# The sum of the output stage formed in PSUM on top of x, and the set-up spread over the first projection

**Profile.** How to read it: one execution, slowest core, us unless ns; L and a number is a source line. 1 busy time by engine, 2 the same in 40 slices (tenths; PEclk the granted TensorE clock), 3 DMA queues, 4 the chain that set the end, 5 groups by cost and what they waited for, 6 DMA issues and landing times.

```text
span 4841.9 us, 39775 instructions
## 1 busy us (share of the span) xinstructions
PE 3802.2 (79%) x12644; PEld 1643.9 (34%) x12644; DVE 3324.7 (69%) x4760; ACT 1750.5 (36%) x2430; POOL 400.0 (8%) x428
## 2 busy tenths in 40 slices
PE   3346649987889749987889848988798949997887
PEld 2004413322444313332444413333344413432222
DVE  2344439987767638987767746989677726897665
ACT  1453227775111027776111025778011104571000
POOL 0000000001211000000212000000211100002221
PEclk9668879998999879998999978999899979998888
DMA  5883378887989868878888867878888853357888
GB/s 170 320 321 115 90 247 275 267 284 274 334 319 339 304 222 298 281 275 279 325 316 320 335 210 277 288 251 313 296 319 329 328 181 108 111 203 280 334 340 334
DMA packets 361453, 1308.72 MB, mean 270 GB/s; under 512 B 36646, under 2 KB 71462, under 8 KB 295710
## 3 DMA queue, kind: packets, MB, share of 16 engines
q1 hardware_dynamic: 226078, 869.92, 52.4%
q10 hardware_dynamic: 135168, 436.26, 23.9%
HBM read 840.47 MB, written 465.58 MB: 270 GB/s over the span
## 4 chain that ended last, share of the span: by engine, by line
PE 51%; DMA 14%; DVE 10%; issue 8%; ACT 5%; ACTq 1%; POOL 1%; SPq 0%; DVEq 0%; POOLq 0%
PE bank L692 11%; PE bank L660 9%; PE bank L623 7%; DMA Y<-proj_d 5%; DMA Z<-gate_d 5%; PE bank L695 4%; PE bank L641 4%; PE bank L644 3%; DVE ring L1266 3%; PE bank L547 3%; PE bank L579 2%; PE bank L587 2%; PE bank L569 2%; DMA Z<-pool_d 2%; PE bank L560 2%
## 5 line engine op out<-in xcount | busy, mean ns | idle before, releaser
L692 PE MATMUL bank<-Z,wup 128*128 128x512 f32 x2048 | 998.8, 630 | 153.1 <-DVE ring L1266 63.4
L1266 DVE TENSOR_TENSOR ring<-ring,bank 128x1024 f32<-128x1024 f32 x512 | 601.6, 1216 | 402.7 <-PE bank L695 391.2
L623 PE MATMUL bank<-Z,wpool 128*128 128x512 f32 x1024 | 506.5, 618 | 155.0 <-issue 104.3
L692 PEld LDWEIGHTS bank<-Z,wup 128*128 128x128 f32 x2048 | 399.6, 201 | 648.2 <-issue 500.4
L714 ACT ACTIVATE Z<-ring 128x2048 bf16<-128x2048 f32 x256 | 487.8, 1905 | 208.7 <-ACT Z L721 79.2
L547 PE MATMUL bank<-ring,wproj 128*32 128x512 f32 x2048 | 307.2, 727 | 222.1 <-DMA ring<-in_x 162.8
L996 DVE TENSOR_TENSOR Z<-ring 128x1024 f32<-128x1024 f32 x256 | 312.3, 1220 | 241.8 <-DMA ring<-in_x 239.6
L660 PE MATMUL bank<-Y,taps 128*128 128x512 f32 x1040 | 473.4, 597 | 4.3 <-ACT Y L837 4.3
L918 POOL TENSOR_TENSOR Y<-Y,Z 128x512 f32<-128x512 f32 x128 | 162.1, 1266 | 3132.2 <-DMA Z<-gate_d 3132.2
L623 PEld LDWEIGHTS bank<-Z,wpool 128*128 128x128 f32 x1024 | 196.1, 196 | 459.2 <-issue 378.8
L641 PE MATMUL bank<-Y,wscan 128*128 128x512 f32 x512 | 306.9, 681 | 19.4 <-ACT Y L834 19.4
(11 more groups left out here) (163 smaller groups left out, 4429.8 us busy)
## 6 DMA issues: line engine op xcount, KB each, us to landing
ring<-in_x SPq DMA_DIRECT2D x512, 1024.0 KB, 8.7
out<-ring ACTq DMA_DIRECT2D x256, 1024.0 KB, 10.8
Z<-pool_d SPq DMA_DIRECT2D x256, 512.0 KB, 5.1
pool_d<-Z SPq DMA_DIRECT2D x128, 512.0 KB, 4.4
proj_d<-Z ACTq DMA_DIRECT2D x128, 256.0 KB
sum_d<-Z SPq DMA_DIRECT2D x128, 256.0 KB, 4.9
gate_d<-Z ACTq DMA_DIRECT2D x128, 256.0 KB, 4.7
Z<-sum_d ACTq DMA_DIRECT2D x128, 256.0 KB, 5.5
```

The lines of the kernel that those rows point to most:

```text
L623: mm(dst, wpool[:, h, o * P:(o + 1) * P], pl[j % 2][:, h, :], start=h == 0, stop=False)
L692: mm(bank[:, 2 * pair[e] + m, :], wup[:, h * P:(h + 1) * P], up[p % 2][:, a:a + 512], start=True, stop=False)
L1266: tt(xv, xv, bank[:, 2 * pair:2 * pair + 2, :].rearrange("p k n -> p (k n)"), ALU.add).then_inc(s["added"], 1)
```

**Old kernel.**

| | before |
|---|---|
| median of 3 runs | 4829.49 us |
| lowest, highest | 4822.98, 4848.8 us |
| profiled execution, its own time | 4843.75 us |
| span of the profile | 4841.9 us |
| PE, DVE, ACT, POOL busy | 79%, 69%, 36%, 8% |
| DMA moved | 1308.72 MB, 270 GB/s over the span |

**Task.**

```python
def _L0_conv_ref(x, w_in, w_out, weights):
    B, C, H, W = x.shape
    xp = jnp.einsum('bchw,mc->bmhw', x, w_in)
    fs = jnp.fft.fftshift(jnp.fft.fft2(xp, norm='ortho'), axes=(-2, -1))
    mag = jnp.abs(fs) + EPS
    ...
    gain = jnp.einsum('ahw,cahw->chw', aw, w_map)
    gain = 1.0 + WEIGHT_RANGE * jnp.tanh(gain)
    hf = r > HIGH_FREQ_RATIO * max_r
    gain = jnp.where(hf[None], gain, 1.0)
    enh = mag * gain[None] * jnp.exp(1j * jnp.angle(fs))
    x_enh = jnp.fft.ifft2(jnp.fft.ifftshift(enh, axes=(-2, -1)), norm='ortho').real
    out = jnp.einsum('bmhw,cm->bchw', x_enh, w_out)
    return x + out

def _L1_conv_ref(x, gn_w, gn_b, w_in, w_dw, row_wd, row_bd, row_wv, row_bv, col_wd, col_bd, col_wv, col_bv, w_out):
    residual = x
    mu = jnp.mean(x, axis=(1, 2, 3), keepdims=True)
    var = jnp.var(x, axis=(1, 2, 3), keepdims=True)
    y = (x - mu) * lax.rsqrt(var + EPS)
    y = y * gn_w[None, :, None, None] + gn_b[None, :, None, None]
    h, w = (H // DS, W // DS)
    y = y.reshape(B, C, h, DS, w, DS).mean(axis=(3, 5))
    y = jnp.einsum('oc,bchw->bohw', w_in, y)
    y, gate = (y[:, :INNER], y[:, INNER:])
    y = lax.conv_general_dilated(y, w_dw, ..., feature_group_count=INNER, ...)
    y = jax.nn.silu(y)
    ...
    y = 0.5 * (rows + cols)
    y = y * jax.nn.sigmoid(gate)
    y = jnp.einsum('oc,bchw->bohw', w_out, y)
    y = jax.image.resize(y, (B, C, H, W), method='bilinear')
    return residual + y

x = _L0_conv_ref(x, ...)
x = _L1_conv_ref(x, ...)
```

**Patch.** In stage E, ScalarE copies each half of x from the ring into its pair of PSUM banks (`seed_x`), up to two halves of a step ahead; TensorE's products are accumulated on top of it (`start=False`); ScalarE copies the sum back to the ring (`evict`) and issues the store in the same step. VectorE's adds are gone. The order on ScalarE in step i is: the Fourier copies, evict (i, 0), seed (i+1, 1), evict (i, 1), seed (i+2, 0), store of i.

The set-up is no longer ahead of A0. Each of the 17 gain chunks (load, products, tanh) stands ahead of one of the first 17 pairs of half-steps of A0; the weights are mixed after them, the row is turned round by SyncE in half-step 39, and VectorE finishes in half-step 42. `mv_setup` is gone.

```diff
--- before.py
+++ after.py
@@ -132,6 +132,7 @@
 
 
 SLOTS = 6
+GCHUNKS = NSLOT // 16
 ROWSTEPS, STEPS = 36, 71
 PIECES = 76
 TE_TAPS = [4, 0, 1, 2, 3]
@@ -293,7 +294,7 @@
 
             return a.rearrange("p (r w) -> p w r", w=4) if col else rows4(a)
 
-        names = """consts_in basis_in0 basis_in1 gain_ps gain_t rowb_out rowb_in ve_setup te_setup mv_setup phase
+        names = """consts_in basis_in0 basis_in1 gain_ps gain_t rowb_out rowb_in ve_setup te_setup phase
         x_in0 x_in1 x_in2 x_in3 x_in4 x_in5 x_out0 x_out1 x_out2 x_out3 x_out4 x_out5
         ve_pool pool_done square_done proj_ps proj_st proj_out0 proj_out1 pool_out0 pool_out1
         img_in0 img_in1 img_in2 img_in3 s1_ps s2_ps s3_ps s4_ps h1_st f_st h2_st xe_st xe_out0 xe_out1
@@ -301,7 +302,7 @@
         st_in0 st_in1 gram_ps ve_stat st_done part_a res_a part_b part_c tot_in tot_ps var_set var_root stat_done ps_out
         pads_done pl_in0 pl_in1 stk_in0 stk_in1 low_ps norm_done conv_ps ve_conv s_ready seeded
         z_ps v_ps tanh_done gates_done take_done scans_done merged sum_out0 sum_out1 gtanh_done g_st gate_out0 gate_out1
-        rg_in0 rg_in1 pl_gate y_fin xe_in0 xe_in1 up_rows up_ready up_ps added"""
+        rg_in0 rg_in1 pl_gate y_fin xe_in0 xe_in1 up_rows up_ready up_ps x_seeded added"""
         s = {n: ctx.enter_context(nc.semaphore(n)) for n in names.split()}
 
         order = stages(B)
@@ -354,10 +355,13 @@
                      (yv(768, 16)[0:GK, :], t["wgain"])]
             for dst, src in pairs:
                 sp.dma_start(dst, src).then_inc(s["consts_in"], 16)
-            for n in range(NSLOT // 16):
+
+            def load_basis(n):
                 if n >= 2:
                     sp.wait_ge(s["gain_ps"], n - 1)
                 sp.dma_start(basis[n % 2], t["basis"][:, 16 * n:16 * n + 16, :]).then_inc(s[f"basis_in{n % 2}"], 16)
+            load_basis(0)
+            load_basis(1)
 
             nxt = [0]
 
@@ -382,11 +386,13 @@
                         sp.dma_start(ring[:, q, :], x[b, h * P:(h + 1) * P, p * 2048:(p + 1) * 2048]).then_inc(s[f"x_in{q}"], 16)
                     nxt[0] += 1
             load_upto(SLOTS - 1)
-            sp.wait_ge(s["gain_t"], NSLOT // 16)
-            sp.dma_start(rowb_d, extra[:, :, ROWB - 256], allow_slow_non_contiguous=True).then_inc(s["rowb_out"], 16)
-            sp.wait_ge(s["rowb_out"], 16)
-            sp.dma_start(yv(1024, P * CM)[0:1, :].rearrange("o (m l) -> o m l", l=P), rowb_d.rearrange("(o l) m -> o m l", o=1),
-                         allow_slow_non_contiguous=True).then_inc(s["rowb_in"], 16)
+
+            def move_rowb():
+                sp.wait_ge(s["gain_t"], GCHUNKS)
+                sp.dma_start(rowb_d, extra[:, :, ROWB - 256], allow_slow_non_contiguous=True).then_inc(s["rowb_out"], 16)
+                sp.wait_ge(s["rowb_out"], 16)
+                sp.dma_start(yv(1024, P * CM)[0:1, :].rearrange("o (m l) -> o m l", l=P), rowb_d.rearrange("(o l) m -> o m l", o=1),
+                             allow_slow_non_contiguous=True).then_inc(s["rowb_in"], 16)
 
             def half_step(b, a):
 
@@ -419,6 +425,10 @@
                 if kind == "A":
                     for a in range(64):
                         half_step(b, a)
+                        if a % 2 and 2 <= a // 2 + 2 < GCHUNKS:
+                            load_basis(a // 2 + 2)
+                        if a == 2 * GCHUNKS + 5:
+                            move_rowb()
                     for q in range(2):
                         sp.wait_ge(s[f"pool_out{q}"], 256 * (b + 1))
                 if kind == "B":
@@ -513,7 +523,8 @@
             mm = nc.tensor.matmul
             pe.wait_ge(s["consts_in"], 16 * 13)
             pe.wait_ge(s["ve_setup"], 5)
-            for n in range(NSLOT // 16):
+
+            def gain_chunk(n):
                 q = n % 2
                 pe.wait_ge(s[f"basis_in{q}"], 16 * (n // 2) + 16)
                 if n >= 2:
@@ -522,20 +533,21 @@
                     for j in range(3):
                         last = mm(bank[:, q, k * CM:(k + 1) * CM], basis16[q][:, k, :], wgain[j], start=j == 0, stop=j == 2)
                 last.then_inc(s["gain_ps"], 1)
-            pe.wait_ge(s["ve_setup"], 8)
-            wt = [yv(h * P, P) for h in range(2)]
-            for o in range(2):
-                for v, col in ((gnw, 0), (gnb, 2)):
-                    for h in range(2):
-                        mm(bank[:, 2, col + o:col + o + 1], rawpool[:, h, o * P:(o + 1) * P], v[:, h:h + 1], start=h == 0, stop=h == 1)
-            for h in range(2):
-                mm(bank[:, 3, 0:1], wt[h], ones[:, 0:1], start=h == 0, stop=h == 1)
-            for h in range(2):
-                mm(bank[:, 4, 0:P], wt[h], wt[h], start=h == 0, stop=h == 1)
-            for h in range(2):
-                last = mm(bank[:, 5, 0:SIDE], wt[h], wpool[:, h, :], start=h == 0, stop=h == 1)
-            last.then_inc(s["te_setup"], 1)
-            pe.wait_ge(s["mv_setup"], 1)
+
+            def mix_weights():
+                pe.wait_ge(s["ve_setup"], 8)
+                wt = [yv(h * P, P) for h in range(2)]
+                for o in range(2):
+                    for v, col in ((gnw, 0), (gnb, 2)):
+                        for h in range(2):
+                            mm(bank[:, 2, col + o:col + o + 1], rawpool[:, h, o * P:(o + 1) * P], v[:, h:h + 1], start=h == 0, stop=h == 1)
+                for h in range(2):
+                    mm(bank[:, 3, 0:1], wt[h], ones[:, 0:1], start=h == 0, stop=h == 1)
+                for h in range(2):
+                    mm(bank[:, 4, 0:P], wt[h], wt[h], start=h == 0, stop=h == 1)
+                for h in range(2):
+                    last = mm(bank[:, 5, 0:SIDE], wt[h], wpool[:, h, :], start=h == 0, stop=h == 1)
+                last.then_inc(s["te_setup"], 1)
 
             def project(b, p):
                 n = 32 * b + p
@@ -591,6 +603,10 @@
             for k, (kind, b, other) in enumerate(order):
                 if kind == "A":
                     for p in range(32):
+                        if p < GCHUNKS:
+                            gain_chunk(p)
+                        if p == GCHUNKS:
+                            mix_weights()
                         project(b, p)
                 if kind == "B":
                     for n in range(PIECES):
@@ -685,15 +701,14 @@
                         pe.wait_ge(s[f"xe_in{p // 2 % 2}"], 64 * (8 * b + p // 4 + 1))
                         pair = [(2 * u + e) % 3 for e in range(2)]
                         for e in range(2):
-                            if 2 * u + e >= 3:
-                                pe.wait_ge(s["added"], 2 * u + e - 2)
+                            pe.wait_ge(s["x_seeded"], 2 * u + e + 1)
                             for m in range(2):
                                 a = e * 1024 + m * 512
-                                mm(bank[:, 2 * pair[e] + m, :], wup[:, h * P:(h + 1) * P], up[p % 2][:, a:a + 512], start=True, stop=False)
+                                mm(bank[:, 2 * pair[e] + m, :], wup[:, h * P:(h + 1) * P], up[p % 2][:, a:a + 512], start=False, stop=False, skip_group_check=True)
                         for r in range(4):
                             g32 = slice(32 * r, 32 * r + 32)
                             last = mm(bank[:, 2 * pair[r // 2] + r % 2, :], wxe[g32, p % 2, h * P:(h + 1) * P], xe_c[p // 2 % 2][g32, :],
-                                      start=False, stop=True)
+                                      start=False, stop=True, skip_group_check=True)
                         last.then_inc(s["up_ps"], 1)
                 leave(pe, k)
 
@@ -701,12 +716,11 @@
         @block.scalar
         def _(act):
             A = nc.scalar.activation
-            for n in range(NSLOT // 16):
-                q = n % 2
+
+            def tanh_chunk(n):
                 act.wait_ge(s["gain_ps"], n + 1)
                 dst = gains[:, :, 16 * n:16 * n + 16] if n < 16 else extra
-                A(dst, bank[:, q, 0:16 * CM].rearrange("p (k m) -> p m k", m=CM), ACT.Tanh).then_inc(s["gain_t"], 1)
-            act.wait_ge(s["mv_setup"], 1)
+                A(dst, bank[:, n % 2, 0:16 * CM].rearrange("p (k m) -> p m k", m=CM), ACT.Tanh).then_inc(s["gain_t"], 1)
 
             def square(b, a):
                 src = x_ready(act, "A", b, a)
@@ -783,6 +797,8 @@
             for k, (kind, b, other) in enumerate(order):
                 if kind == "A":
                     for a in range(64):
+                        if a % 2 == 0 and a // 2 < GCHUNKS:
+                            tanh_chunk(a // 2)
                         half_step(b, a)
                     proj_landed(b)
                 if kind == "B":
@@ -875,18 +891,40 @@
                     load_enhanced(0)
                     load_gating(2)
                     load_gating(3)
+                    def pair_of(i, e):
+                        m = (2 * (64 * b + i) + e) % 3
+                        return bank[:, 2 * m:2 * m + 2, :].rearrange("p k n -> p (k n)")
```

(92 more changed lines are left out.)

**Forecast.** It took transfers to bound the first projection, and DMA and TensorE, not VectorE, the output stages. From 4829.5 us, -35 for the set-up and +70 for the output stages gave 4865 us, range 4770 to 4970.

**After the run.** Change in run time: +0.73%.

The changed kernel takes 4875.1 us (median of five runs, 4867.84 to 4875.46), before 4829.49 us: ratio 1.0073, 95% interval 1.0055 to 1.0091, so 35 us slower by the ratio (0.0073 x 4829) and 46 us by the medians. The change in time is under 1%, but clear of the scatter: the slowest execution of before took 4848.8 us, the fastest of after 4867.84 us.

A forecast was written before the change was run, and what follows sets the result against it.

The forecast's parts named there:

- -35 us for the set-up: Set-up: x flows from the start, but shares the stream with the basis; of some 95 us about 35 remain as gain.
- +70 us for the output stages: Four output stages: +20 us for each of the three full ones and +10 for the last.
- ScalarE's load: Output stage: ScalarE gets four copies of 1024 columns a step, 4.2 us, beside Fourier copies and output and gating transfers.
- the issues that hold ScalarE's queue: Output stage: one issue of an output or gating transfer can hold ScalarE for 9.0 us in the last stage.
- Its counter-argument: Holds shrink while ScalarE copies, output stages stay as they are, set-up gives back 50 us: 4780 us; faster had 0.36.
- The ring: Output stage: load 9.0 us, store 16.3 us and about 2.5 steps hold a slot 43 us against 42: no slack.
- The +20 us of each full stage: Three full output stages: each estimated 20 us longer, from ScalarE's added copies, issue holds and a ring without slack.
- +10 was forecast: Last output stage: estimated 10 us longer, where a step took 7.0 us at DMA share 0.86 before.
- the small transfer that turns a row round by way of DRAM: Set-up: the small rowb transfer holds the sync queue's x loads for about 15 us.
- other terms of the -35 us: Set-up: basis of 8.4 MB shares the stream, 27 us; six ring slots' head start of 6.3 MB lost, 20 us.
- taking its adds away would free nothing: Output stage: VectorE, busy 346 of 473 us, does not bound it, so removing its adds frees nothing the end waits for.

The follow-up runs named there:

- a second run with the same full stages: The changed kernel with four pairs of PSUM banks in place of three in the last output stage; 4866.9 us, ratio 1.0051 to the kernel before.

**Why the prediction was right: the sum, and the reasons behind it.**

**The direction and the time.** The forecast was 4865 us, slower, with 4770 to 4970 us as the range; 4875.1 us was measured, 0.73% slower (0.55 to 0.91%), a change so small that the range took in the time of before as well. That the two parts would go opposite ways, a gain in the set-up and a larger loss in the output stage, was right. Run with the old output stage, the spread set-up takes 0.28% (0.16 to 0.41%) less than before; the new output stage then costs 1%, 49 us. That the sum came out so near is luck in part: the forecast was -35 us for the set-up and +70 us for the output stages, the traces have -19 and +54 us, and the two misses of 16 us cancel.

**The main cause of the loss.** The copies of x into PSUM ahead of TensorE's products (the seeds) and the copies of the sum back were put on ScalarE, whose queue also issues the loads of the output stage (scan sums, gates, Fourier result). Its instructions run in order, so TensorE waits behind the issues. In one step of the first output stage a result was ready at 1222.2 us, and ScalarE came to copy it back at 1229.75 us, after six issues, of which one took 4.21 us, a table load and a root. TensorE stood still for 6.09 us, and its granted clock was 0.50 in the next 4 us. With the change, the three full output stages took 1543 us; with the spread set-up and VectorE's old adds, 1501 us. With these loads issued by SyncE instead, it was 1461 us with seeds and 1461 us with adds. So the loss in the full stages, 42 us of the 57 us of all four (29 us by a second run with the same full stages, 1530 us), is there only as long as the loads and the copies share one queue. TensorE's waits say the same: in the three full stages it waited 20 us for adds, 52 us for seeds, and 28 us for seeds once SyncE issued the loads; its busy time for the same products was 1307, 1324 and 1287 us. With the same issues left on ScalarE and only dealt out over the steps, later rather than earlier, the three stages took 1513 us, 31 us less. So it is not only that SyncE issues the loads sooner.

**The second cause.** With three pairs of PSUM banks, copy back and seed follow one another, 2.2 us, where the add took 1.22 us. Steps without Fourier work grew from 4.70 to 5.38 us. A fourth pair in the last stage brought 4.70 us back, and the stage from 462 to 453 us. With the loads issued by SyncE, the last stage still took 459 us with seeds and 446 us with adds, so this part of the loss does not come from the loads. Steps with Fourier work hide this handover (6.43 us with and without the change).

**ScalarE's load.** The prediction took 1.06 us for a copy of 1024 columns, 4.2 us a step, from a square of the same size; 1.01 and 1.03 us were measured. It also named the issues that hold ScalarE's queue, with one of 9.0 us. That was the mechanism, though the prediction gave it no price of its own. Its counter-argument, that such holds shrink while ScalarE copies, came true in the last stage: by the timelines ScalarE's issues took 360 us of it before and 144 us after. In the full stages they stayed at 118 to 129 us each, and there the loss arose.

**The ring.** The prediction held that a slot would be taken for 43 us where six steps give 42, so that x would come late. This step failed. The seeds waited for x once in the whole run, 3.8 us. The sum took 16.3 us for a store from the last stage and used it for all four, but in the first full stage a store landed in 9.8 us even before the change, which gives about 37 us for a slot against six steps of 7.4, 44 us. In the last stage it landed in 9.8 us after the change. Before, ScalarE issued stores there with nothing else to do and single store issues took up to 9.06 us; after, the longest took 0.37 us. This fits a queue that ran ahead of the transfers and no longer does, but it was not tested; in any case the latency was not fixed. The +20 us of each full stage rested in part on this step; in the traces they were +20.6, +9.7 and +11.5 us, and +12.2 us in the last where +10 was forecast. The total, +54 for +70 us, is near for a partly wrong reason.

**The set-up.** -35 us were forecast and -19 us stand in the trace, -14 to -17 us by the timed runs. The term that was most clearly mis-sized is the one for the small transfer that turns a row round by way of DRAM: about 15 us of held loads were set for it. SyncE was held for 41 us (217 to 258 us), and for 30 us of it the DMA engines moved 22 to 30 GB/s. In the old set-up the same transfer landed in 22.8 us. The 26 us above the estimate are more than the 16 us by which the gain fell short, so other terms of the -35 us must have been too pessimistic; no run took them apart.

**VectorE.** That taking its adds away would free nothing was right. Its busy time fell by 576 us, and with the loads off ScalarE the full stages were as long with adds as without.

**Issues are not free.** Moving the loads of the output stage from ScalarE to SyncE took 82 us from the three full stages, with bytes and number of transfers unchanged. The Trainium skill, page "DMA: Bandwidth & Descriptors", section "Issuing engines are not separate DMA queues", says that transfers of all issuers run on the same 16 engines, and that issuing from several saves only the sequencer's issue time, "usually small relative to the DMA itself". The runs agree that the issuer's time is what can be saved; that it is small does not always hold here, with single issues of 4.21 and 8.4 us on an engine that others wait for.

**What to carry to other kernels.**

Before work that another engine waits for is put on an engine with low busy time, look at what else stands in its queue: transfer issues count as idle in the busy share, and everything behind them waits in order. In the last output stage of before, ScalarE had 0.00 us of busy time, and its issues took 360 of 450 us. When an accumulator is seeded and copied back by one engine, count the banks: here two serial copies and their handovers needed one more pair than a single add, except where other work lay in between. A latency read in one stage is no constant of a ring calculation for another. And a small round trip through DRAM is suspect on the queue that feeds a transfer-bound stage: here it kept that queue for 41 us, though what it cost the kernel was not measured.

**What the runs showed that was not expected.**

- The loads on ScalarE were costly before the change too: with VectorE's adds and the loads issued by SyncE the kernel takes 4775.5 us, 1.2% less than before (0.95 to 1.5%), with 40 us of it in the three full output stages. Whether it is earlier issue or what else stood behind the issues was not tried apart.
- A single issue of a 256 KB load held ScalarE's queue for 0.44 us in one place, 4.21 us in another and up to 8.4 us in the last stage; issued by SyncE, one took 13.17 us. What lengthens it was not measured. On SyncE these issues add up to more time (215 us in the first output stage, where ScalarE's took 124 us), but no seed and no copy back stands behind them there.
- Splitting the two copies between two engines made the kernel 3.2% slower than before, though ScalarE had half its copies less to do: with the copy back on VectorE, the seeds waited 175.9 us for it in one stage.
- Of 14 us lost in the last stage, 5 us remain with four pairs of banks and the old quick step; that is within the 7 us by which single stages scatter, and whether it has a cause is open.
- A stop of TensorE costs more than its length: after 6.09 us of standing still, four products took 3.78 us at a granted clock of 0.50, where they take 1.98 us at 1.00.
